# One transformer layer on eight cores: attention without the rotary turn, transposes straight from PSUM, and new orders on every engine

**Profiler page.** One profiled execution on the slowest core, in us unless ns is written; L12 is line 12 of the kernel. 1 busy time (PEld: TensorE's weight loads), 2 busy tenths in 40 slices (PEclk: granted clock), 3 DMA queues, 4 the chain that ended last, 5 costly groups with the idle time before them and its releaser, 6 DMA issues.

```text
span 95.0 us, 1565 instructions; the slowest of 8 cores (90.0 to 95.0 us)
## 1 busy us (share of the span) xinstructions
PE 76.3 (80%) x552; PEld 58.5 (62%) x552; DVE 79.0 (83%) x129; ACT 49.2 (52%) x79; POOL 66.3 (70%) x61
## 2 busy tenths in 40 slices
PE   5956499792298489999999488697999998996950
PEld 5945276480285257877786357574778857884840
DVE  4790976500999999999999999999999999779990
ACT  6004549220351988266780999968941966250200
POOL 7892938992481899949998796999900089999100
PEclk9999999999999966999999999999999999999999
DMA  2999978999982085300000000000003012000343
GB/s 34 254 291 285 306 214 91 187 297 341 322 314 81 16 219 85 147 0 0 7 0 0 3 0 3 7 0 0 0 0 110 0 16 101 0 0 35 139 155 112
DMA packets 5719, 9.92 MB, mean 104 GB/s; under 512 B 592, under 2 KB 1104, under 8 KB 5712
## 3 DMA queue, kind: packets, MB, share of 16 engines
q1 hardware_dynamic: 5712, 9.83, 36.2%
HBM read 8.78 MB, written 1.05 MB: 103 GB/s over the span
## 4 chain that ended last, share of the span: by engine, by line
DVE 47%; DMA 17%; issue 16%; SPq 6%; POOL 5%; PE 5%; DVEq 1%; POOLq 0%
DMA x_in<-in_x 17%; DVE kT L572 4%; DVE x_in L580 3%; DVE mx L599 3%; POOL fb_y L184 3%; DVE v_t L587 3%; DVE res_prob L621 3%; DVE v_b L553 3%; DVE q_b L537 2%; DVE mx L594 2%; DVE den L609 2%; DVE qT L566 2%; SPq L221 2%; DVE x_in L632 2%; DVE stat L481 2%
## 5 line engine op out<-in xcount | busy, mean ns | idle before, releaser
L334 ACT ACTIVATE k_diag<-kT 32x512 f32<-32x512 f32 x16 | 10.1, 628 | 4.7 <-DVE kT L572 4.5
L420 POOL TENSOR_TENSOR stat<-stat,minus_half 128x1 f32<-128x1 f32 x8 | 4.8, 597 | 10.7 <-DVE stat L486 10.7
L334 ACT ACTIVATE p_diag<-x_in 32x512 f32<-32x512 f32 x16 | 10.1, 629 | 4.0 <-DVE x_in L632 3.8
L193 POOL TENSOR_TENSOR by_cos<-k_b,cs 128x512 f32<-128x512 f32 x4 | 7.0, 1760 | 4.2 <-DVE k_b L545 4.2
L481 DVE BATCH_NORM_STATS2 stat<-x_in 128x6 f32<-128x512 f32 x4 | 2.8, 694 | 8.4 <-DMA x_in<-in_x 8.4
L755 PE MATMUL q_ps<-wq_hi,xT 128*128 128x512 f32 x16 | 5.4, 416 | 3.4 <-DVE q_b L537 3.4
L775 PE MATMUL f_ps<-two_over_e 128*128 128x128 f32 x30 | 6.1, 387 | 1.1 <-DVE two_over_e L657 1.1
L755 PE MATMUL k_ps<-wk_hi,xT 128*128 128x512 f32 x16 | 5.9, 454 | 1.1 <-ACT xT L311 1.1
L755 PE MATMUL v_ps<-wv_hi,xTv 128*128 128x512 f32 x16 | 5.2, 408 | 1.5 <-DVE v_b L553 1.2
L775 PEld LDWEIGHTS f_ps<-two_over_e 128*128 128x128 f32 x30 | 5.7, 294 | 1.1 <-DVE two_over_e L657 1.1
L841 PE MATMUL s_ps<-k_diag,qT 128*32 128x128 f32 x128 | 5.1, 306 | 1.6 <-DVE qT L566 1.0
(11 more groups left out here) (138 smaller groups left out, 239.2 us busy)
## 6 DMA issues: line engine op xcount, KB each, us to landing
x_in<-in_x SPq DMA_DIRECT2D x4, 256.0 KB, 5.3
fb_y<-in_wkT SPq DMA_DIRECT2D x2, 512.0 KB, 7.0
x_yn<-in_wqT SPq DMA_DIRECT2D x2, 512.0 KB, 10.2
res_prob<-in_wvT SPq DMA_DIRECT2D x2, 512.0 KB, 18.1
x_yn<-in_wfT SPq DMA_DIRECT2D x1, 1024.0 KB, 12.2
fb_y<-in_woT SPq DMA_DIRECT2D x1, 1024.0 KB, 14.4
res_prob<-in_res SPq DMA_DIRECT2D x4, 256.0 KB, 2.9
out<-fb_y SPq DMA_DIRECT2D x2, 256.0 KB, 2.0
```

What stands on the lines that cost most here:

```text
L193: eng.tensor_tensor(halves(scratch[0]), halves(src), angle(t, 0), ALU.mult).then_inc(turned, 1)
L334: last = act.activation(dst[t % 2][quad, r * E:(r + 1) * E], src[quad, :], ACT.Copy)
L420: pool.tensor_tensor(stat[t][:, RSTD:RSTD + 1], stat[t][:, VAR_EPS:VAR_EPS + 1], minus_half[:], ALU.pow).then_inc(pow_done, 1)
```

**Timings so far.**

| | before |
|---|---|
| time, median of 3 | 96.81 us (95.75 to 96.9) |
| span of the profiled execution, slowest core | 95.0 us |
| spans of the eight cores | 90.0 to 95.0 us |
| PE busy | 76.3 us (80%) |
| DVE busy | 79.0 us (83%) |
| POOL busy | 66.3 us (70%) |
| ACT busy | 49.2 us (52%) |
| DVE share of the chain that ended last | 47% |
| DMA moved | 9.92 MB |

**Task.**

```python
# B, S, E = 4, 1024, 512; H, D = 16, 32
def attn(x, Wq, bq, Wk, bk, Wv, bv, Wo, bo):
    q = (x @ Wq.T + bq).reshape(B, S, H, D)          # k, v alike
    q, k = _apply_rope(q, cos, sin), _apply_rope(k, cos, sin)
    qk = jnp.einsum('bshd,bstd->bsht', q, k) / jnp.sqrt(jnp.float32(D))
    att = jax.nn.softmax(qk, axis=-1)
    out = jnp.einsum('bsht,bstd->bshd', att, v)
    out = jnp.swapaxes(out, 1, 2).reshape(B, S, E)
    return out @ Wo.T + bo

def ffn(x, weight, bias):
    alpha = jnp.mean(jnp.abs(weight), axis=1, keepdims=True)
    return x @ (jnp.where(weight >= 0, 1.0, -1.0) * alpha).T + bias

x = x + attn(_layernorm(x), Wq, bq, Wk, bk, Wv, bv, Wo, bo)
x = x + ffn(_layernorm(x), weight, bias)
```

**Patch.** The rotary turn is left out: both vectors of a score have the same angle, and a turn common to both leaves their product as it is. The three biases move behind the block transposes: VectorE transposes q, k and v out of PSUM, and GpSimd adds the bias to the result. The q, k, v products and the projections rotate over four banks, and the scores alternate between two. The softmax's offset is added by two half-width instructions with the subtraction, and its division stays in PSUM. Biases of q, k, v and the offsets come as one small tensor instead of rows spread over all partitions. The second norm's scale is applied to the product after it, not to the input of it. The sum over |W| moves to GpSimd. Weights are laid out so that a load is contiguous, the loads have a new order, and so have the lists of all engines.

```diff
-        attended = [o_ps, k_ps, o_ps, k_ps]
-        projected = [a_ps, q_ps, a_ps, q_ps]
+        t_ps, o_ps = bank("t_ps"), bank("o_ps")
+        s_ps = [bank(f"s_ps{i}") for i in range(2)]
+        b0, b1, b2, b3 = (bank(f"b{i}") for i in range(4))
+        q_ps, k_ps, v_ps = [b1, b2, b2, b2], [b0, b3, b3, b1], [b0, b1, b0, b3]
+        projected, alpha_ps = [b0, b1, b2, b3], b3
...
@@ SyncE: loads
             load_x(0)
+            sp.dma_start(eye[:], ident).then_inc(eye_ld, 16)
+            weight("k", wk, 0)
             load_x(1)
-            sp.dma_start(eye[:], ident).then_inc(eye_ld, 16)
-            weight_head("k", wkT)
+            weight("k", wk, 1)
+            weight("q", wq, 0)
+            weight("q", wq, 1)
             load_x(2)
-            weight_tail("k", wkT)
-            weight_head("q", wqT)
-            weight_tail("q", wqT)
-            row(bk_row, bk, row_ld["k"])
-            sp.dma_start(cs[:].rearrange("p (t c) -> p t c", t=TILES), rope).then_inc(cs_ld, 16)
-            sp.dma_start(off_pair[:], off).then_inc(off_ld, 16)
-            row(bq_row, bq, row_ld["q"])
+            weight("v", wv, 0)
+            weight("v", wv, 1)
             load_x(3)
-            weight_head("v", wvT)
-            weight_tail("v", wvT)
-            row(bv_row, bv, row_ld["v"])
+            sp.dma_start(small[:], consts).then_inc(small_ld, 16)
...
@@ GpSimd
+            def biased(dst, src, at):
+
+                return pool.tensor_tensor(
+                    dst[:].rearrange("p (j n h) -> p j n h", j=QD, h=H),
+                    src[:].rearrange("p (h n j) -> p j n h", h=H, j=QD),
+                    small[:, at].unsqueeze(1).unsqueeze(1).broadcast_to([P, QD, NA, H]), ALU.add)
+
+            def key_bias(t):
+                pool.wait_ge(k_turned, t + 1)
+                if t == 0:
+                    pool.wait_ge(small_ld, 16)
+                else:
+                    pool.wait_ge(k_diag_done, t)
+                biased(kT, k_raw, BK).then_inc(kT_done, 1)
+
+            def value_bias(t):
+                pool.wait_ge(v_turned_back, t + 1)
+                v = v_t[t % 2][:].rearrange("p (i d) -> p i d", d=D)
+                pool.tensor_tensor(v, v, small[:, BV].unsqueeze(1).broadcast_to([P, PAIRS, D]),
+                                   ALU.add).then_inc(v_done, 1)
...
@@ VectorE
             def keys_T(t):
-                dve.wait_ge(k_r_done[t], 2)
+                dve.wait_ge(k_mm, t + 1)
                 if t >= 1:
-                    dve.wait_ge(k_diag_done, t)
-                dve.transpose(by_token(kT), by_head(k_r)).then_inc(kT_done, 1)
+                    dve.wait_ge(kT_done, t)
+                dve.transpose(k_raw[:], k_ps[t][:]).then_inc(k_turned, 1)
...
             def shifted(t):
...
-                dve.tensor_tensor(m, m, off_pair[:].unsqueeze(1).broadcast_to([P, PAIRS, 2]),
-                                  ALU.add).then_inc(off_done, 1)
-                dve.wait_ge(off_done, t + 1)
-                dve.tensor_tensor(s, s,
-                                  mx[b][:].unsqueeze(2).broadcast_to([P, 2 * PAIRS, H]),
-                                  ALU.subtract).then_inc(sub_done, 1)
+                for c in range(2):
+                    dve.scalar_tensor_tensor(s[:, c], s[:, c], column(small, OFFS + c),
+                                             m[:, c].unsqueeze(2).broadcast_to([P, PAIRS, H]),
+                                             ALU.subtract, ALU.subtract).then_inc(sub_done, 1)
...
+                dve.scalar_tensor_tensor(y[t][:, part], src[:, part], column(stat2[t], RSTD), alpha2[:, part],
+                                         ALU.mult, ALU.mult).then_inc(y_done, 1)
...
@@ TensorE: the list, from the end of q of tile 1
+            pe.wait_ge(k_turned, 1)
             value(0)
             scores(0)
+            x_T(2)
+            pe.wait_ge(q_turned, 1)
+            value(1)
+            pe.wait_ge(k_turned, 2)
             key(2)
+            scores(1)
             x_T(3)
+            pe.wait_ge(q_turned, 2)
             query(2)
-            value(1)
-            scores(1)
+            pe.wait_ge(v_turned, 1)
+            value(2)
+            pe.wait_ge(v_turned, 2)
             key(3)
-            query(3)
-            value(2)
             scores(2)
             attend(0)
+            pe.wait_ge(k_turned, 3)
+            alpha()
+            pe.wait_ge(q_turned, 3)
+            query(3)
             attend(1)
+            pe.wait_ge(v_turned, 3)
+            out_project(0)
+            scores(3)
...
```

More of the change, by code:

```diff
@@ L31, with build @@
 BN, MEAN, VAR, VAR_EPS, RSTD, SHIFT, NEG_MEAN = slice(0, 6), 6, 7, 8, 9, 10, 11
-def build(nc, x, res, wqT, wkT, wvT, woT, wfT, bq, bk, bv, bo, fb, ident, off, rope, out):
+BQ, BK, BV, OFFS = slice(0, H), slice(H, 2 * H), slice(2 * H, 2 * H + D), 2 * H + D
+CONSTS = 2 * H + D + 2
+def build(nc, x, res, wq, wk, wv, wo, wf, bo, fb, ident, consts, out):
     with ExitStack() as ctx:
@@ L55, in build @@
         w_sign = sb("w_sign", KC * E, F32R)
-        alpha2 = sb("alpha2", E)
-        bq_row, bk_row, bv_row, bo_row, fb_row = (sb(n, E) for n in ("bq_row", "bk_row", "bv_row", "bo_row", "fb_row"))
+        alpha2, bo_row, fb_row = sb("alpha2", E), sb("bo_row", E), sb("fb_row", E)
         two_over_e = sb("two_over_e", P)
         eye = sb("eye", P)
-        off_pair = sb("off_pair", 2)
+        small = sb("small", CONSTS)
         minus_half, warm = sb("minus_half", 1), sb("warm", 1)
-        cs = sb("cs", TILES * 2 * HALF)
         x_in = sb("x_in", E, bufs=TILES)
@@ L77, in build @@
+        probT = sb("probT", E)
         mx, den, rden = sb("mx", 2 * PAIRS, bufs=2), sb("den", PAIRS, bufs=2), sb("rden", PAIRS, bufs=2)
[L78 to L82, removed]
-        stat1, stat2 = sb("stat1", 16, bufs=TILES), sb("stat2", 16, bufs=TILES)
@@ L96, in build @@
+        projected, alpha_ps = [b0, b1, b2, b3], b3
+        ffn_ps, last_ffn_ps = [b0, b1, b2], [b0, b1]
         x_in_ld, x_res_ld, stored = sem("x_in_ld", TILES), sem("x_res_ld", TILES), sem("stored", TILES)
[L97 to L100, removed]
+        eye_ld, small_ld, bo_ld, fb_ld = sem("eye_ld"), sem("small_ld"), sem("bo_ld"), sem("fb_ld")
@@ L102, in build @@
+        w_ld = {n: sem(f"w{n}_ld", 2 if n in "qkv" else 1) for n in "qkvof"}
         HEAD, TAIL = slice(0, KC * E // 2), slice(KC * E // 2, KC * E)
@@ L105, in build @@
         PARTS = {n: len(parts) for n, parts in SPLITS.items()}
-        w_hi_done = {n: sem(f"w{n}_hi_done", PARTS[n]) for n in "qkvo"}
+        w_hi_done = {n: sem(f"w{n}_hi_done") for n in "qkvo"}
         w_lo_done = {n: sem(f"w{n}_lo_done") for n in "qkvo"}
@@ L138, in cols, with column @@
             return buf[:, c * P:(c + 1) * P]
[L140 to L149, removed]
+        def column(stat, n):
+            return stat[:, n:n + 1]
         def zeros(eng, buf, done):
@@ L186, in turn @@
[L186 to L205, removed]
         def finish(eng, t, part=slice(0, E), nth=0):
             eng.wait_ge(y_done, t + 1 + nth)
-            eng.wait_ge(x1_fb_done[t], 1)
+            eng.wait_ge(x1_fb_done, t + 1)
             eng.tensor_tensor(y[t][:, part], y[t][:, part], x1_fb[t][:, part],
@@ L317, in xT_for_v @@
                     act.wait_ge(v_mm, t)
-                for r in range(QD):
-                    last = act.activation(
-                        xTv[:].rearrange("p (c j r n) -> p r c j n", c=2 * KC, j=QD, r=QD)[:, r],
-                        xT[t % 2][:].bitcast(F32).rearrange("p (c r j n) -> p r c j n", c=2 * KC, j=QD, r=QD)[:, r],
-                        ACT.Copy)
-                last.then_inc(xTv_done, 1)
+                act.activation(xTv[:].rearrange("p (c j n) -> p c j n", c=2 * KC, j=QD),
+                               xT[t % 2][:].bitcast(F32).rearrange("p (c n j) -> p c j n", c=2 * KC, j=QD),
+                               ACT.Copy).then_inc(xTv_done, 1)
             def diagonal(t, dst, src, zeroed, src_done, read, done):
@@ new lines, in abs_sum_rest, with residual, add_fb @@
+            def abs_sum_rest():
+                w_abs = stage["f"]
+                pool.wait_ge(sum_half, 1)
+                pool.tensor_tensor(chunk(w_abs, 0), chunk(w_abs, 0), chunk(w_abs, 1), ALU.add).then_inc(sum_done, 1)
+            def residual(t):
+                pool.wait_ge(x_res_ld[t], 16)
+                if t == 0:
+                    pool.wait_ge(bo_ld, 16)
+                pool.tensor_tensor(x_res[t][:], x_res[t][:], bo_row[:], ALU.add).then_inc(res_done, 1)
+            def add_fb(t):
+                pool.wait_ge(x1_done, t + 1)
+                if t == 0:
+                    pool.wait_ge(fb_ld, 16)
+                pool.tensor_tensor(x1_fb[t][:], x1[t][:], fb_row[:], ALU.add).then_inc(x1_fb_done, 1)
@@ new lines, in _ @@
+            key_bias(0)
+            split_lo(pool, "v", 1)
+            query_bias(0)
+            key_bias(1)
+            rstd1(3)
+            query_bias(1)
+            value_bias(0)
```

(205 more changed lines are left out.)

470 lines of the change are left out of this document (166 added, 304 removed).

**Outcome.** The edit saved 4.3% of the run time.

| | before | changed |
|---|---|---|
| time, median of 5 | 96.9 us (95.75 to 98.08) | 92.8 us (91.93 to 97.38) |
| ratio to before, 95% interval | | 0.9572 (0.9508 to 0.9636) |
| slowest span of the profiled execution | 95.0 us | 90.2 us |
| mean of its eight spans | 92.5 us | 89.3 us |
| DVE busy | 79.0 us | 59.9 us |

What follows compares the result with a forecast made beforehand. Loads bound the kernel up to 24 us, then VectorE, with TensorE next. 21 plus 53 plus 6 plus 3.5 us gave a span of 83.5, with 1.8 more about 85; predicted 84.5 us, range 80 to 90.5.

Steps and rivals of the forecast that it cites:

- What bounds the kernel: Loads up to 24 us, then VectorE, never free in the middle stretches; TensorE comes next.
- the 23 that I had added up from its groups: Work leaving VectorE: biases, offset, tile 0's turn, sum over |W|, transposes, first norms; near 23 of its 79.0 us.
- the 83.5 that I had added up: Forecast span in us: 21 to the first v product, 53 of work, 6 of stalls, 3.5 for output and store.
- The work behind the first v product: After v starts: 53 us of work, some 6 us of stalls, 3.5 us for the last output and store.
- The start of the v product: First v product at about 21 us, not 28, as loads ahead lose three 256 KB rows and the angles.
- three rows of 256 KB that I took for loads ahead of v: Loads before the first v product that the change drops, with the angles, bringing its start to about 21 us.
- The way to no gain: GpSimd between transposes and scores, additions over 2 us, small tensor loaded last; waits pass to TensorE, time near 96 us.

**Why the prediction was wrong.**

**The main cause of the 4.3%.** It is the rotary turn that is left out. Left out of the kernel before alone, with banks, biases, loads and orders as they were, it brought the median from 96.64 us down to 92.51; the whole change takes 92.36 to 92.8. The ratios are less even, 0.9723 for the turn and 0.957 for the whole, with overlapping intervals, so that the turn is most of the gain, and perhaps all: the span averaged over the cores fell by 3.2 us with the turn alone and by 3.1 with everything. The one turn that VectorE did itself (4.3 us of its work) is worth 2.5 us of the median: 94.01 us without it. In the averaged span it gives 2.2 of the 3.2 us, and GpSimd's seven turns, 32 us of work that stood between a product and its transposes, the remainder. The two ratios, 0.9738 without the one turn (interval 0.01 to each side) and 0.9723 without any (0.014), do not show this remainder.

**What bounds the kernel: right.** I said that VectorE sets the pace of the kernel before and TensorE comes next. VectorE fell from 79.0 to 59.9 us of busy time, 19 us of the 23 that I had added up from its groups (splitting the weights takes it 6.2 us now where it took 4.2, which I had not counted), and in the changed kernel TensorE is busy without a gap from 35 to 65 us. The Trainium skill, Perfetto Trace Analysis, section Identifying the Most-Contended Engine, tells one to begin with the engine of the highest occupancy, and to judge TensorE by its weight loads instead of its matmuls. By that rule it was VectorE with 83%, against 62% of weight loads, and the trace agrees; it also shows how soon that ends, as only some 4 us of the 19 came out in the time.

**The work behind the first v product: right in its sum, 62.5 us.** I put 53 us of matmuls there, 6 us of stalls, and 3.5 us for the last output and store. On the one core that had full clock throughout, 62.9 us passed from there to the end: 55.1 us with TensorE busy, 4.6 us idle and 3.2 us behind its last matmul. So some luck is in the sum, as the matmuls were put 2 us too low and the stalls 1.4 us too high. Leaving 16 matmuls (3.75 us) out of the changed kernel shortened this stretch by 2.4 to 2.8 us on average.

**The start of the v product: wrong, 4.1 us.** I let the loads set it and put it at 21 us. It came at 25.1 on average (26.4 before). Ahead of it TensorE has the products of q and k for two tiles to make, which need 11.2 us by the 2.8 us that I used myself for one; on the slowest core TensorE made them without a gap from 11.6 to 24.4 us, the first in part at a clock of 0.50. I counted TensorE's work from the first v product on, and not what lies ahead of it. Of the 6.7 us by which the profiled span (90.2 us) is longer than the 83.5 that I had added up, this is the largest part. The loads were worth less, too: of the three rows of 256 KB that I took for loads ahead of v, the kernel before issues the third behind the weights of v.

**The clock and the slowest core: missing from the sum.** The sum took every matmul at full clock. The changed kernel makes TensorE pause for 3.0 us before the second v product, and on seven of eight cores the granted clock of 32 to 37 us was then 0.50 to 0.75; on the slowest it was 0.50 (1.2 GHz) for 5.5 us, in which one product took 5.5 us instead of 2.8. The stretch behind the first v product was 64.2 us on average where full clock gave 62.9, and the slowest core is 0.9 us over the mean span. So 83.5 us of span plus 4.1 for the start, 1.7 for the stretch (64.2 less 62.5) and 0.9 for the slowest core is the 90.2 us that was profiled; another 1.8 us is the step from span to time, as before, and the median lies 0.8 above that execution. (By the sum the forecast would have been 85.3 us; it was put at 84.5.)

**The way to no gain: in part it came true.** I had named GpSimd's place between transposes and scores, with the wait passed on through the fixed lists. Such a wait happened once: tile 3's scale stood on GpSimd behind the additions of q and k, ScalarE waited 5.65 us for it, and TensorE 3.0 us behind ScalarE. With that one norm moved behind the copy for v, the gap was 0.5 to 0.8 us and the kernel took 90.42 us. I had priced it as a loss of the whole gain; it cost about 2 us. The rest did not happen: the small tensor landed at 18.8 us, ahead of the first addition at 20.0, and the additions to q and k took 1.5 to 1.6 us (one of the eight 2.6) and not over 2.

**Where the expected gain went.** The fastest of the kernels measured was no version of the changed one. The kernel before, with its old banks and compute orders, without the turn, with one row of 256 KB loaded in place of three, no angles, and the last x tile loaded ahead of the weights of v, took 89.4 us beside 92.36 for the changed kernel. (It adds the bias of k to q and v as well, so it shows a time and is no finished kernel.) From the first v product on it needs 59.8 to 60.2 us on every core, where the changed kernel needs 64.2 to 64.6 on average. So the rotating banks, the transposes straight from PSUM and the new orders together did not pay here: what they took off VectorE was no longer the bound once the turn had gone, and their orders brought the pause. (The kernel before without turn and biases, transposing straight from PSUM into its one buffer for k, took 97.32 us: no gain, with 12 us of waits of VectorE for that buffer.) At full clock the two stretches are 62.9 and 60.1 us, 2.8 apart. Moving the one norm, which shortens the pause of 2.96 us to 0.77, brings the 62.9 to 61.4; where the other 1.3 us lie is not shown. The further 1.3 to 1.7 us in the mean are lowered clock. Not tried were the changed kernel's banks under the old orders.

**What to carry to other kernels.**

Before you price work that leaves the fullest engine, add up the next engine's work from its first useful instruction to its last: here TensorE's four products ahead of the v product fill 11.6 to 24.4 us, and of the time to its start only 0.5 to 0.7 us is a wait for another engine's last piece. Try the part that removes work alone before the rewrite around it: the turn alone brought the median down by 4.1 us, as much as the whole change, and the rewrite brought a new wait in the fixed lists. When a step is moved to an engine with slack, look at what stands behind it there: one 128x1 scale behind two additions cost TensorE a pause of 3.0 us.

**What the runs showed of the hardware.**

**A pause can cost more than its length.** In the changed kernel, behind the 3.0 us in which TensorE did nothing, its granted clock was 0.50 for about 5.5 us on the slowest core. The core that kept its clock at 1.00 had the same pause, 2.96 us, and went from its first v product to the end in 62.9 us; the slowest took 65.1.

**Dense matmuls got a third speed on one chip.** In the changed kernel with one norm moved, the granted clock stood at 0.81 from 24 to 33 us on a core whose TensorE was busy for 8.41 of these 9 us, with a stretch at 1.00 behind it and one at 0.82 after that. Read in steps of 1 us it is 0.81 in each from 23 to 33 us, so it is no mean of the two levels of 1.2 and 2.4 GHz. The Trainium skill, TensorE: Matmul & The Clock Gate, Part 1 (The HAM clock gate), tells of a peak-current limiter that holds a whole die at 13/16 of its clock once three of its cores run dense matmuls. 13/16 is 0.8125, and the trace agrees with the level. It does not agree with the die as a whole: from 24 to 30 us cores 6 and 7 were at 0.82 and 0.83 and cores 4 and 5 of the same die at 1.00. All four kernels that ran on that chip show such stretches; none of the three on the other chip does, though the one with the shortest span keeps TensorE as busy. So a mean clock does not compare kernels that ran on different chips.
